# Normalizer sums as extra columns of the key-value matrix, and a later start of GpSimd's bias rows, in a two-layer graph transformer

### What does this kernel compute?

```python
# layer 0, attention: 8 heads of 64, features of 32 per head
kv = jnp.einsum('bshd,bshf->bhdf', k_prime, v)
z = jnp.einsum('bshd,bhdf->bshf', q_prime, kv)
normalizer = jnp.einsum('bshd,bhd->bsh', q_prime, k_prime.sum(axis=1))
z = z / (normalizer[..., None] + 1e-06)
return z.reshape(b, s, h) @ W_out + b_out
# layer 1
xn = _layernorm(x, axis=-1)
x = x + _L1_gnn_ref(xn, ...) + _L1_mix_ref(xn[None], ...)[0]   # each adds a bias row
```

### Which lines change?

The masked key sums are written as four more columns behind each head group's 256 columns of the key-value matrix (260 columns a group), cut with it into high and low parts, and multiplied with it: each matmul of z gives the four normalizers too. The two token tiles and two head groups of z now stand in four banks (4 and 5, 2 and 3). VectorE's additions and reciprocals are taken for each tile, and the scaling for each half tile. Apart from this, GpSimd's four additions wait until the block for the queries is cut, where they waited for the second layer's normalized tokens.

```diff
+ZW = D // 2 + HEADS // 2
-        ksb = sb("ksb", [P, 2, 4])
-        ks_hi = sb("ks_hi", [P, 2, 4], F32R)
-        ks_lo = sb("ks_lo", [P, 2, 4], F32R)
+        z_banks = ((bank[4], bank[5]), (bank[2], bank[3]))
...
             rsqrt("ln2")
-            pool.wait_ge(sem("ln2_lo"), nth("ln2_lo", 2))
+            pool.wait_ge(sem("raw_used"), raw_index(Q1) - UNSPLIT + 1)
             base1()
...
             for tt in range(NT):
                 for m in range(2):
                     a = slice(m * T + tt * P, m * T + (tt + 1) * P)
-                    ins = mm3(bank[3][:, 64 + 8 * tt + 4 * m:68 + 8 * tt + 4 * m], qf_hi[:, a], qf_lo[:, a],
-                              ks_hi[:, m, :], ks_lo[:, m, :], True, True)
-            ins.then_inc(sem("norms_done"), 1)
-            for tt in range(NT):
-                for m in range(2):
-                    a = slice(m * T + tt * P, m * T + (tt + 1) * P)
-                    b = slice(m * 256, (m + 1) * 256)
-                    ins = mm3(bank[4 + tt][:, b], qf_hi[:, a], qf_lo[:, a], wide_hi[:, b], wide_lo[:, b], True, True)
+                    b = slice(m * ZW, (m + 1) * ZW)
+                    ins = mm3(z_banks[tt][m][:, 0:ZW], qf_hi[:, a], qf_lo[:, a], wide_hi[:, b], wide_lo[:, b], True, True)
                 ins.then_inc(sem("z_done"), 1)
...
-            high("kv", wide_hi[:, 0:512], fb[:, 0:512], "kv_f", 2)
+            high("kv", wide_hi[:, 0:2 * ZW], fb[:, 0:2 * ZW], "ksums", 2)
...
             for m in range(2):
-                dve.tensor_tensor(fb[:, m * 256:(m + 1) * 256], bank[2 + m][:, 0:256], blockmask[:, :],
+                dve.tensor_tensor(fb[:, m * ZW:m * ZW + 256], bank[2 + m][:, 0:256], blockmask[:, :],
                                   ALU.mult).then_inc(sem("kv_f"), 1)
-            for m in range(2):
-                dve.tensor_tensor(ksb[:, m, :], blockmask[:, 0:256:HD], bank[2 + m][:, 256:257].to_broadcast([P, 4]),
-                                  ALU.mult).then_inc(sem("ksb"), 1)
-            dve.wait_ge(sem("ksb"), 2)
-            dve.tensor_copy(ks_hi[:, :, :], ksb[:, :, :]).then_inc(sem("ks_hi"), 1)
-            dve.wait_ge(sem("ks_hi"), nth("ks_hi", 1))
-            dve.tensor_tensor(ks_lo[:, :, :], ksb[:, :, :], f32(ks_hi[:, :, :]), ALU.subtract)
+                dve.tensor_tensor(fb[:, m * ZW + 256:(m + 1) * ZW], blockmask[:, 0:256:HD],
+                                  bank[2 + m][:, 256:257].to_broadcast([P, 4]), ALU.mult).then_inc(sem("ksums"), 1)
...
             low_block(3)
-            dve.wait_ge(sem("norms_done"), 1)
-            dve.tensor_scalar(nrm[:, :, :], bank[3][:, 64:80].rearrange("p (t h) -> p t h", t=NT), NORM_EPS, None,
-                              ALU.add).then_inc(sem("nrm"), 1)
-            dve.wait_ge(sem("nrm"), 1)
-            dve.reciprocal(rden[:, :, :], nrm[:, :, :]).then_inc(sem("rden"), 1)
-            dve.wait_ge(sem("rden"), 1)
-            dve.wait_ge(sem("deg_done"), 1)
-            dve.tensor_copy(deg[:, :], bank[7][:, 0:4:2]).then_inc(sem("deg"), 1)
             for tt in range(NT):
                 dve.wait_ge(sem("z_done"), nth("z_done", tt + 1))
-                dve.tensor_tensor(xn[:, tt, :].rearrange("p (h f) -> p h f", h=HEADS),
-                                  bank[4 + tt][:, :].rearrange("p (h f) -> p h f", h=HEADS),
-                                  rden[:, tt, :].unsqueeze(2).to_broadcast([P, HEADS, HD]),
-                                  ALU.mult).then_inc(sem("z_xn"), 1)
+                for m in range(2):
+                    dve.tensor_scalar(nrm[:, tt, 4 * m:4 * m + 4], z_banks[tt][m][:, 256:ZW], NORM_EPS, None,
+                                      ALU.add).then_inc(sem("nrm"), 1)
+                dve.wait_ge(sem("nrm"), 2 * tt + 2)
+                dve.reciprocal(rden[:, tt, :], nrm[:, tt, :]).then_inc(sem("rden"), 1)
+                if tt == 1:
+                    dve.wait_ge(sem("deg_done"), 1)
+                    dve.tensor_copy(deg[:, :], bank[7][:, 0:4:2]).then_inc(sem("deg"), 1)
+                dve.wait_ge(sem("rden"), tt + 1)
+                for m in range(2):
+                    ins = dve.tensor_tensor(xn[:, tt, m * 256:(m + 1) * 256].rearrange("p (h f) -> p h f", h=4),
+                                            z_banks[tt][m][:, 0:256].rearrange("p (h f) -> p h f", h=4),
+                                            rden[:, tt, 4 * m:4 * m + 4].unsqueeze(2).to_broadcast([P, 4, HD]), ALU.mult)
+                ins.then_inc(sem("z_xn"), 1)
```

More of the change, by code:

```diff
@@ L1168, in _ @@
                 low("adj", adj_lo[:, h, :], bank[h][:, :], adj_hi[:, h, :], h + 1)
-            low("kv", wide_lo[:, 0:512], fb[:, 0:512], wide_hi[:, 0:512])
+            low("kv", wide_lo[:, 0:2 * ZW], fb[:, 0:2 * ZW], wide_hi[:, 0:2 * ZW])
             low("pr_b", pr_lo[:, D:2 * D], bank[7][:, :], pr_hi[:, D:2 * D])
             low_block(3)
-            dve.wait_ge(sem("norms_done"), 1)
-            dve.tensor_scalar(nrm[:, :, :], bank[3][:, 64:80].rearrange("p (t h) -> p t h", t=NT), NORM_EPS, None,
-                              ALU.add).then_inc(sem("nrm"), 1)
```

### What does the profiler show before the change?

How to read it: one execution, slowest core, us unless ns; L and a number is a source line. 1 busy time by engine, 2 the same in 40 slices (tenths; PEclk the granted TensorE clock), 3 DMA queues, 4 the chain that set the end, 5 groups by cost and what they waited for, 6 DMA issues and landing times.

```text
span 288.8 us, 4402 instructions
## 1 busy us (share of the span) xinstructions
PE 272.7 (94%) x1645; PEld 235.5 (82%) x1645; DVE 219.7 (76%) x406; ACT 127.8 (44%) x182; POOL 28.0 (10%) x32
## 2 busy tenths in 40 slices
PE   7999999999899869999899978999999999999995
PEld 7898888886796659988769966898898998988573
DVE  6999999867678695958678999975866668555273
ACT  4385747455523322686143833445534543522031
POOL 3100000000100293000025400000000000000010
PEclk9999999999999977999999999999999999999999
DMA  6896240313301268212500333974645640000001
GB/s 170 348 354 246 90 148 0 148 52 135 142 2 47 99 220 308 82 66 75 216 2 10 138 117 145 373 262 174 239 145 154 247 170 9 0 0 0 0 0 73
DMA packets 6898, 37.59 MB, mean 130 GB/s; under 512 B 1626, under 2 KB 1626, under 8 KB 2660
## 3 DMA queue, kind: packets, MB, share of 16 engines
q1 hardware_dynamic: 6596, 37.37, 35.9%
q10 hardware_dynamic: 288, 0.03, 0.1%
HBM read 36.88 MB, written 0.52 MB: 130 GB/s over the span
## 4 chain that ended last, share of the span: by engine, by line
PE 65%; DVE 26%; issue 3%; ACT 3%; DMA 1%; POOL 1%; POOLq 0%; ACTq 0%; DVEq 0%
PE bank L384 17%; PE bank L385 17%; PE bank L386 16%; DVE w_lo L1044 7%; PE bank L452 3%; PE bank L427 2%; DVE bnst L1019 2%; PE bank L391 2%; PE bank L451 2%; DVE xT_lo L1036 1%; DMA ewf<-ew 1%; PE bank L626 1%; PE bank L419 1%; PE bank L402 1%; PE bank L393 1%
## 5 line engine op out<-in xcount | busy, mean ns | idle before, releaser
L1044 DVE TENSOR_TENSOR w_lo<-raw,w_hi 128x2048 fp32r<-128x2048 f32 x30 | 70.4, 2360 | 14.4 <-ACT w_hi L844 14.3
L844 ACT ACTIVATE w_hi<-raw 128x2048 fp32r<-128x2048 f32 x30 | 57.4, 1913 | 34.4 <-PE bank L386 23.1
L384 PE MATMUL bank<-xT_hi,w_hi 128*128 128x256 f32 x204 | 60.1, 294 | 4.1 <-DVE w_lo L1044 4.1
L385 PE MATMUL bank<-xT_lo,w_hi 128*128 128x256 f32 x204 | 58.8, 288 | 0.0
L386 PE MATMUL bank<-xT_hi,w_lo 128*128 128x256 f32 x204 | 58.7, 288 | 0.0
L384 PEld LDWEIGHTS bank<-xT_hi,w_hi 128*128 128x128 f32 x204 | 40.4, 198 | 5.3 <-DVE w_lo L1044 3.1
L385 PEld LDWEIGHTS bank<-xT_lo,w_hi 128*128 128x128 f32 x204 | 40.3, 198 | 0.3
L386 PEld LDWEIGHTS bank<-xT_hi,w_lo 128*128 128x128 f32 x204 | 40.2, 197 | 0.0
L384 PE MATMUL bank<-w_hi,wide_hi 128*128 128x512 f32 x88 | 35.4, 402 | 1.8 <-DVE w_lo L1044 1.8
L935 ACT ACTIVATE fa<-bank,colsb 128x256 f32<-128x256 f32 x44 | 18.5, 472 | 37.6 <-PE bank L386 37.6
L385 PE MATMUL bank<-w_lo,wide_hi 128*128 128x512 f32 x88 | 34.8, 395 | 0.0
(11 more groups left out here) (302 smaller groups left out, 544.4 us busy)
## 6 DMA issues: line engine op xcount, KB each, us to landing
raw<-stream SPq DMA_DIRECT2D x33, 1024.0 KB, 4.9
rows<-rows SPq DMA_DIRECT2D x2, 512.0 KB, 8.1
xs<-x SPq DMA_DIRECT2D x2, 256.0 KB, 3.3
out<-xs SPq DMA_DIRECT2D x2, 256.0 KB, 2.0
rows<-rows SPq DMA_DIRECT2D x1, 256.0 KB, 3.3
b2s<-wf SPq DMA_DIRECT2D x1, 128.0 KB, 11.3
b2s<-b SPq DMA_DIRECT2D x1, 128.0 KB, 6.1
small_raw<-small SPq DMA_DIRECT2D x1, 48.0 KB, 3.7
```

Of the source, the lines that this page charges most:

```text
L384: pe.matmul(o, a_hi, b_hi, start=first, stop=False)
L385: pe.matmul(o, a_hi, b_lo, start=False, stop=False)
L844: act.activation(w_hi[i % SLOTS][:, :], raw[:, r % RAWS, :], ACT.Copy).then_inc(sem("hi_cut"), 1)
L1044: dve.tensor_tensor(w_lo[i % SLOTS][:, :], raw[:, raw_index(i) % RAWS, :], f32(w_hi[i % SLOTS][:, :]), ALU.subtract).then_inc(sem("raw_use ...
```

### What were the times without the change?

| what | value |
|---|---|
| time, median of 3 | 292.34 us |
| profiled execution, its own time | 291.09 us |
| span of the profile | 288.8 us |
| TensorE busy | 272.7 us (94%) |
| VectorE busy | 219.7 us (76%) |
| ScalarE busy | 127.8 us (44%) |
| GpSimd busy | 28.0 us (10%) |
| chain of waits: TensorE, VectorE | 65%, 26% of the span |
| splits `w_lo`, 128x2048, 30 of them | 2360 ns mean |

### Faster or slower?

Change in run time: -0.63%.

| | before | after |
|---|---|---|
| time, median of 20 runs each | 291.20 us | 288.83 us |
| ratio, 95% interval | | 0.9937 [0.9915, 0.9959] |
| profiled execution, its own time | 291.09 us | 287.84 us |
| span of the profile | 288.8 us | 285.8 us |

The kernel is faster by 0.6%, which is clear of 1 but far under 2%. The time before, taken anew beside that of the change, is 291.20 us; 292.34 us was the median of the first three of its runs.

The account below looks back on a forecast made before the run. TensorE was taken to bound the kernel, with VectorE's handing over of operands deciding at both places. The terms +0.9 - 1.0 - 2.5 = -2.6 us gave 289.7 us, range 287.8 to 293.3 us.

Parts of the forecast that it names:

- The extra columns: At the normalizer: twelve matmuls (1.4 us) go, but the second scaled tile, both transposes and all behind come 0.9 us later.
- Its own pieces, 0.35 + 0.27 + 0.2 us: Ahead of the second tile on VectorE: an addition pair 0.35, a reciprocal 0.27, two more instructions' start costs 0.2 us.
- The split: Second layer's head: with GpSimd's additions behind both splits, the first loses 1.0 us; TensorE's wait falls to about 1.6 us.
- The clock: Second layer's head: with the wait ending near 104.5 us the clock probably stays up, giving back about 2.5 us.
- The working, 6.4 x (1 - 12/19): Clock gain: 6.4 us of slow work, at 12 matmuls in 2 us against 19 at full clock; about 2.5 us.
- The rival on the slow side: Idle pieces before the transposes, about 1 us each, drop the clock there and at the second place: 295 us; slower 0.14.

### Why was the prediction right: the wait for the key block, and what its clock cost?

The forecast was 289.7 us, 2.6 us less, with faster as the likeliest case; measured were 288.83 us, 2.4 us less in the median and 0.63% (1.8 us) less as a ratio. Two terms used here: the lowest span of a kernel is that of its least disturbed run, and what a run "lost" is its span above that.

**The main cause.** GpSimd's four bias additions now start behind VectorE's splits (the subtractions `w_lo` = `raw` - `w_hi`) of the key and the query block, and not over them. This takes 1.1 us off the wait that TensorE has for the split of the key block at the head of the second layer (2.67 us before, 1.59 us after), and with the shorter wait the clock hardly ever falls to half at the dense key matmuls behind it. The later start alone took the lowest span from 285.9 to 284.8 us and the ratio to 0.9911 [0.9882, 0.9941]. The normalizer columns cost 0.6 us (lowest span 286.5 us with them alone). Together 285.4 us, 0.5 us less than before; the other 1.0 us of the mean span (288.2 to 286.7 us) is less time lost, 1.3 us a run where it was 2.3.

**Luck in the sum.** By these measured parts the change is +0.6 - 1.1 - 1.0 = -1.5 us in the mean, where the forecast had +0.9 - 1.0 - 2.5 = -2.6 us. That it came within 0.3 us of the difference of the medians is in part luck: half of the runs before are bad ones and few of those after, and then a median moves further than a mean.

**The extra columns, forecast as 0.9 us lost.** The step was right in kind: removing twelve matmuls (1.4 us) gains nothing, as TensorE then stands for VectorE's scaled tiles (0.81 and 0.51 us), and the second tile comes later. With the aggregation put ahead of the transposes one of these waits was gone, the other was 0.18 us, and the lowest span fell by 1.1 us, which shows that the waits were the loss. The term was mis-sized: 0.6 us measured. Its own pieces, 0.35 + 0.27 + 0.2 us, add up to 0.8 and not 0.9 us, and I took full length for each small instruction: a pair of additions takes 0.22 us, not 0.35, and the copy of the degrees only 0.12 us of the line.

**The split, forecast as 1.0 us won.** Right in size: 3.37 to 2.29 us. The picture behind it (the additions and the splits slow each other down, 3.3 us each) was wrong, though by luck it gave the same number. With one addition of four put back over the static split, the key split took 3.37 us again, the wait was 2.65 us and the ratio 1.0022 [0.9987, 1.0058]; with the additions begun just after the query split had started, that split took 2.28 us and the first addition 3.28 instead of 1.29. The two engines take turns for whole instructions: in these traces an addition that comes during a split waits for its end, then keeps the next split out for about 1.1 us. So the gain hung on the one addition that waited during the static split, and not on how many overlapped. The Trainium skill's page "SBUF — State Buffer", section "Who interferes with whom", says that a VectorE instruction with two inputs in SBUF contends with a GpSimd instruction that reads SBUF, that their shared ports are an exclusive lock, and that the order of issue decides who is blocked. The trace agrees, with the two durations above.

**The clock, forecast as 2.5 us won.** The step was that the clock falls inside the wait of 2.67 us, that the key matmuls behind it then run at half speed, and that with the shorter wait it stays up. The link holds. In all four profiles with a wait of 2.63 to 2.68 us the clock fell at the key matmuls (twice the kernel before, once the columns alone, once with one addition put back), in three of them inside the wait and in one 0.7 us behind its end; in none of the ten others did it, be the wait 1.6 us, gone by another order, or as long as ever but filled with nine extra matmuls. The time lost says the same. In one comparison 25 of 47 runs of before lost 2.5 us or more, against none of 12 with the later start alone and none of 12 with the wait filled; in another 13 of 22, against none of 11 of the kernel after and 1 of 12 with the additions begun over the query split. (With the columns alone it was 5 of 12. Less clear are the two changes of order on top of the change, one at a time: 2 of 12 each, beside 8 of 23 of before.)

What failed is the size. The working, 6.4 x (1 - 12/19), gives 2.4 us, and by the trace the slow key matmuls stood from 105.48 to about 111.6 us, 6.1 us. One deep fall cost more than that: 34 runs of the kernel before at a clock of 0.986 or 0.987 have spans of 288.8 to 289.5 us, 2.9 to 3.6 us over the lowest. But I took it that every run before had such a fall, since the one profile did. Of the four profiles above two have 6.8 us at half clock there, the other two 3.4 us; of 97 runs of the kernel before 50 lost 2.5 us or more, 35 lost 1.0 to 2.5 us and 12 less. So the average win is 1.0 us, not 2.5. The Trainium skill's page "TensorE: Matmul & The Clock Gate" (section "Part 1: The HAM clock gate") says that TensorE's recent activity decides between the two levels and that the same kernel can meet the gate differently from run to run. Such a spread is what these runs show.

**Where part of it went.** The mean granted clock is 0.989 before and after. The time at half clock did not shrink, it lay elsewhere: in the profile after the clock fell at 168 us, where VectorE is busy for 1.9 of 2 us and TensorE has slack (the kernel before had it busy for 0.39 us from 168 to 170 us, at full clock), and in the tail, where TensorE has nothing left. That run's span, 285.8 us, is 0.4 us over the lowest. Falls at about 68 and 80 us also appear in single profiles and cost more, about 1.6 us (284.1 us of span in a run with a fall at 68 us, 282.5 us in the undisturbed run of the same kernel). Why a fall turns up at 68 us in one run and at 80 us in another was not settled; no experiment here sets it.

**The rival on the slow side**, that the new idle pieces ahead of the transposes bring a fall of their own, is not shown. A fall at 69 to 72 us was seen in a profile of the kernel after, but also in one with the old normalizer and none of these pieces.

**The median of before.** The forecast started from 292.34 us, the median of three runs; twenty gave 291.20 us. 0.4% of the stated level was chance.

### What carries over to other kernels?

Where GpSimd and VectorE both work from SBUF, look for the GpSimd instruction that is issued just ahead of a VectorE instruction that TensorE waits for: here that one alone cost 1.1 of its 1.29 us, and a start behind it cost nothing, be it one split later (lowest span 285.5 us) or two (285.4 us). A matmul taken away ahead of a wait gains nothing until other work of the same engine is put into the wait; with the aggregation ahead of the transposes and the key split ahead of the static one, on top of this change, the kernel took 0.9889 [0.9859, 0.992] of the time before. Before pricing a clock fall seen in one profile, look at the clock and the span of all runs: count how often it happens, and weigh it by how dense TensorE's work is there.

### What did the runs show of the hardware that was not expected?

- GpSimd's addition of 128x512 and VectorE's split of 128x2048 alternate by whole instructions: 1.29 us alone against 2.73 us when begun 0.16 us into a split of 1.75 us, while that split keeps its 1.75 us and the next one grows from 2.28 to 3.37 us.
- VectorE's subtractions that read PSUM are not held up by the additions: 0.68 us each at 107.08 us in the kernel after, with additions of 1.29 us from 107.24 us on.
- Equal mean clocks do not mean equal losses: at 0.984 the kernel with the later additions alone had a span 1.7 us over its lowest, at 0.986 the kernel before one 3 us over its own.
- In four profiles the clock fell between 67.7 and 69.6 us, 0.3 to 0.9 us behind four matmuls with two rows (2x512), though TensorE counts as busy for the whole of every microsecond from 66 us on. The time that an engine counts as busy does not show the risk; whether the two-row matmuls bring the fall was not tested.
